# Loading and casting weights in one GpSimd DMA, and three smaller edits, in an attention-plus-FFN layer on eight cores

## The chip, the cores and the metric

The kernel runs on all 8 cores of one Trainium2 chip. Each core does the whole layer for two of the 16 sequences; the cores don't talk to each other. The metric is the device time of the slowest core, in microseconds (us).

## What is computed

For each of the 16 sequences (2048 tokens of 1024 channels, f32), with xn the layer norm of x:

```python
xn = layernorm(x)
q, k, v = xn @ wq.T, xn @ wk.T, xn @ wv.T            # 16 heads of 64
q_mag, k_mag = softplus(q), softplus(k)
q_embed = [q_mag*cos(pos*f), q_mag*sin(pos*f)]       # 128 per head
k_embed = the same for k, with a bias per head added to the angle
attn = softmax(q_embed @ k_embed.T / 8) @ v
ffn: gf = sigmoid of a 3-layer net of mean(xn)
     three times: tf = sigmoid(4-layer gelu net(out)); out += coupling(gf, tf) * twist(out)
return x + attn @ wo.T + ffn
```

The FFN weights are cn_w1 (1024x1024), cn_w2 (1024x512), cn_w3 (512x256), cn_w4 (256x1); those of the small net on the mean are gc_w1, gc_w2 and gc_w3. All inputs are f32 in DRAM; the matrix multiplications run in bf16.

## The kernel before

Every instruction is emitted through one helper, `Prog.emit`, which records what each one reads and writes by string keys and turns that into semaphore waits; the instructions of an engine run in the order of emission. All of them have line 170 in the profile, so groups are told apart by tile names. A DMA is an instruction in the queue of its engine: it holds up everything behind it in that queue until its own waits are met. Before the change every DMA is on the SP queue ("sync") and the GpSimd queue holds nothing but four memsets. All data is tiled to 128 partitions. Where the order of two pieces of work matters, both are Python generators, and `drive` takes so many steps of one, then so many of the other.

The program of a core, in order:

1. Constants, and twelve small weight tiles (w3t, gw2t, w4t, gw3t) through `cast_load`: an f32 DMA into the staging tile xt0 or xt1, and a DVE copy that casts into the bf16 tile. Then a short chain DVE, PE, DVE, ACT, DVE on the head biases, and four small DMAs that spread the result (cbdup, sbdup).
2. Only in the first batch: `gen_prep` transposes the four attention weights. Its 32 blocks (8 each of wq, wk, wv in turn, then 8 of wo) go one after the other, each in four steps: (a) load 128 rows as f32 into prepA or prepB and cast with DVE into wtmp (tile wqt1 for even blocks, wkt1 for odd ones), (b) four PE transposes into ps_w0 and a DVE copy into stg (ke1_0 or ke1_1), (c) the same with ps_w1, (d) store stg to DRAM: one DMA for q, k and v, eight DMAs for wo. While layer norm (`gen_ln`) runs, one step of these goes with two of its own. After it, three go with one step of `gen_projembed(0)`, the projections and embeddings of the first head pair. Its steps: loads (1); q: four chunks of 8 matmuls of 512 columns, copied out of ps_w0 and ps_w1 in turn by ACT, and two softplus steps; k the same; v: four times a matmul chunk and a step of four PE transposes with two DVE copies each; a memset; then eight embedding steps (DVE multiplies with three DMAs for each of the two heads). Only when `gen_prep` has been emitted to its end does attention begin, since `drive` runs both to the end first.
3. `gen_attention` of the 8 head pairs, each beside the projections of the next.
4. `gen_norm` (32 steps: a row of sums by DMA into rcps or rcpsB, two f32 matmuls to spread it over 64 partitions, a DVE multiply), six steps to one of `gen_gc` (the net on the mean). rcpsB lies on the bytes of pt0.
5. `alias_barrier(VIEW_PROJ, VIEW_FFN)`: the FFN's tiles lie on the bytes of the attention tiles, so their first writer waits for the last users of all of those. Then `cast_load` of w1t_k and w2t_k for k = 0 to 7 (512 KB and 256 KB of f32 each), through xt0 and xt1.
6. Four quarters of 512 tokens: `gen_ffn` (four steps to one of `gen_wo`, which does the output projection and stores x + attention to ffn_s), and then `gen_final`: for each of four token blocks load ffn_s, add to stream, store out. The first matmul chunk of the FFN reads all eight w1t_k.

Steps 2 (without `gen_prep`) to 6 are then repeated for the second batch, where `gen_projembed(0)` runs alone.

Of the kernel before, what the change touches and what calls it, by code (L numbers as in the profile page):

```python
# [7 lines left out]
F32 = mybir.dt.float32  # L8
# [177 lines left out]
def build_program(S=2048, BATCH=2, DM=1024, NH=16, dbg=False):  # L186
# [5 lines left out]
    SQC = min(1024, S)  # L192
# [58 lines left out]
    A = nc.alloc_sbuf_tensor  # L251
# [26 lines left out]
    gbf2 = A("gbf2", [128, CK // 4], F32)  # L278
    smallt = A("smallt", [1, 8], F32)
    tmpB = [A(f"tmpB{i}", [64, SQC], BF16) for i in range(2)]  # L280
    rowstg0 = A("rowstg0", [128, SQC], F32)
    woTt = [A(f"woTtp{c}", [128, DM], BF16) for c in range(CK)]
    w3t = [A(f"w3t{k}", [128, DM // 4], BF16) for k in range(4)]
    w4t = [A(f"w4t{k}", [128, 1], BF16) for k in range(2)]
# [7 lines left out]
    xsq = A("xsq", [128, DM], F32)  # L292
# [90 lines left out]
    def dma(queue, dst, src, reads, writes, note="", no_waw=False, **kw):  # L383
        return E(queue, "dma_start", dst, src, reads=reads, writes=writes, dma=True,
                 no_waw=no_waw, note=note, **kw)
# [21 lines left out]
    E("vector", "tensor_scalar", smallt[0:1, 0:2], smallt[0:1, 0:2], 0.5, None, ALU.mult,  # L407
      reads=["smallt"], writes=["smallt"])
    def cast_load(dst_ap, dst_key, src_ap, src_key, width, stg_i):
        stg_k = f"xt{stg_i}"  # L410
        dma("sync", xt[stg_i][:, 0:width], src_ap, reads=[src_key], writes=[stg_k])
        E("vector", "tensor_copy", dst_ap, xt[stg_i][:, 0:width], reads=[stg_k], writes=[dst_key])

    for k in range(4):
        cast_load(w3t[k][:], f"w3t{k}", w3_d[k * 128:(k + 1) * 128, :], "dw3", DM // 4, k % 2)
# [33 lines left out]
    def gen_prep(olap):  # L449
        names = {"wq": wq_d, "wk": wk_d, "wv": wv_d, "wo": wo_d}  # L450
        if olap:
            order = [(w, i) for i in range(CK) for w in ("wq", "wk", "wv")] \
                + [("wo", i) for i in range(CK)]
        else:
            order = [(w, i) for w in ("wq", "wk", "wv", "wo") for i in range(CK)]
        for t, (wname, i) in enumerate(order):
            wd = names[wname]
            if True:
                if olap:
                    wtmp = "wqt1" if t % 2 == 0 else "wkt1"  # L460
                elif S >= DM:
                    wtmp = "qh0_0" if t % 2 == 0 else "qh0_1"
                else:
                    wtmp = "xnb0" if t % 2 == 0 else "xnb1"
                if olap:
                    stg = "ke1_0" if t % 2 == 0 else "ke1_1"
                else:
                    stg = "wqt0" if t % 2 == 0 else "wqt1"
                if t % 2 == 0:
                    if olap:  # L470
                        stage_ap, stage_key = prepA[:, 0:DM], prepA_key
                    else:
                        stage_ap, stage_key = T["tmpe"][:, 0:DM], "tmpe"
                else:
                    stage_ap, stage_key = prepB[:, 0:DM], prepB_key
                dma("sync", stage_ap, wd[i * 128:(i + 1) * 128, :],
                    reads=[f"d{wname}"], writes=[stage_key])
                E("vector", "tensor_copy", T[wtmp][:, 0:DM], stage_ap,
                  reads=[stage_key], writes=[wtmp])
                yield  # L480
                for j2 in range(CK // 4):
                    pw = j2 % 2
                    for jj in range(4):
                        j = j2 * 4 + jj
                        E("tensor", "matmul", ps_w[pw][:, jj * 128:(jj + 1) * 128],
                          T[wtmp][:, j * 128:(j + 1) * 128], ident[:], start=True, stop=True,
                          reads=[wtmp, "consts"], writes=[KW[pw]])
                    E("vector", "tensor_copy", T[stg][:, j2 * 512:(j2 + 1) * 512], ps_w[pw][:, :],
                      reads=[KW[pw]], writes=[stg])
                    yield  # L490
                if wname == "wo":
                    for j in range(CK):
                        dma("sync", wT_s[wname][j][:, i * 128:(i + 1) * 128],
                            T[stg][:, j * 128:(j + 1) * 128],
                            reads=[stg], writes=[f"{wname}Ts{i % 2}"], no_waw=True)
                else:
                    dma("sync", wT_s[wname][i], T[stg][:, 0:DM], reads=[stg],
                        writes=[f"{wname}Ts{i % 2}"], no_waw=True)
                yield
# [16 lines left out]
    for s in range(BATCH):  # L516
# [273 lines left out]
        def gen_norm():  # L790
            E("vector", "reciprocal", rowsums[:, :], rowsums[:, :],
              reads=["rowsums"], writes=["rowsums"])
            for h in range(NH):
                j, hh = h // 2, h % 2
                for sq in range(NSQ):
                    pp = (h * NSQ + sq) % 2
                    lo = hh * 64
                    if pp == 0:
                        rc_ap, rck = rcps[0:1, 0:SQC], "rcps"
                    else:  # L800
                        rc_ap, rck = rcpsB[0:1, 0:SQC], "rcpsB"
                    dma("sync", rc_ap, rowsums[h:h + 1, sq * SQC:(sq + 1) * SQC],
                        reads=["rowsums"], writes=[rck, "pt0", "pt1"] if pp else [rck])
                    for m in range(SQC // MMN):
                        E("tensor", "matmul", ps_s[pp][lo:lo + 64, m * MMN:(m + 1) * MMN],
                          onesf[0:1, 0:64], rc_ap[0:1, m * MMN:(m + 1) * MMN],
                          start=True, stop=True, reads=[rck, "consts"], writes=[KS[pp]])
                    E("vector", "tensor_mul", attn_in[j][lo:lo + 64, sq * SQC:(sq + 1) * SQC],
                      attn_in[j][lo:lo + 64, sq * SQC:(sq + 1) * SQC], ps_s[pp][lo:lo + 64, 0:SQC],
                      reads=[f"attnin{j}", KS[pp]], writes=[f"attnin{j}"])  # L810
                    yield
# [201 lines left out]
        def gen_final(q):  # L1013
            for tq in range(QTB):
                tb = q * QTB + tq
                if SQC >= DM:
                    xb = "xsq" if tq % 2 == 0 else "rowstg0"
                    xb_t = xsq if tq % 2 == 0 else rowstg0
                else:
                    xb = f"xt{tq % 2}"  # L1020
                    xb_t = xt[tq % 2]
                dma("sync", xb_t[:, 0:DM], ffn_s[s, tb * 128:(tb + 1) * 128, :],
                    reads=["partD0", "partD1"], writes=[xb])
                E("vector", "tensor_add", T["stream"][:, tq * DM:(tq + 1) * DM],
                  T["stream"][:, tq * DM:(tq + 1) * DM], xb_t[:, 0:DM],
                  reads=[f"stream{tq}", xb], writes=[f"stream{tq}"])
                dma("sync", out_d[s, tb * 128:(tb + 1) * 128, :],
                    T["stream"][:, tq * DM:(tq + 1) * DM],
                    reads=[f"stream{tq}"], writes=[f"outD{tq}"], no_waw=True)
                yield  # L1030
# [57 lines left out]
```

How the kernel before makes its waits and increments, by code:

```python
            def _run(engine):  # L164
                for op in self.ops[eng_name]:
                    for (sem, val) in op.waits:
                        engine.wait_ge(sem, val)
                    if op.method is None:
                        continue
                    inst = getattr(engine, op.method)(*op.args, **op.kwargs)
                    if op.inc_pos is not None:
                        kind, tgt = op.inc_pos
                        if kind == "D":
                            inst.then_inc(self.dma_slots[tgt], 16)
                        else:
                            inst.then_inc(self.eng_sems[tgt], 1)
```

## Time and profile before

| | us |
|---|---|
| median of 2 runs | 4290.19 |
| lowest, highest | 4256.42, 4323.97 |
| the profiled execution's own time | 4218.98 |
| its span (slowest core, core 1) | 4217.1 |
| spans of the 8 cores | 4193.7 to 4217.1 |

| engine | busy us | share of the span |
|---|---|---|
| PE | 2661.8 | 63% |
| PE weight load | 1087.0 | 26% |
| ACT | 1643.2 | 39% |
| DVE | 1446.5 | 34% |
| GpSimd | 0.2 | 0% |

No engine is busy throughout, and the shares are means over stages of different kinds. A reader should therefore take the span apart by stage: what each stage waits for is told by the timeline and by the waits inside a window. "SPq" in a row is the SP queue issuing DMAs; a row such as "3.64 SPq DMA woT_s<-ke x8" stands for eight issues over 3.64 us. A row of a window has, in this order, the window, its length, the busy time of PE, PE weight load, DVE, ACT and GpSimd (POOL), the granted PE clock as a share of 2.4 GHz, the busy share of the 16 DMA engines and what they moved in GB/s. Matmul durations are modelled, and the pitch from one to the next is what the engine takes.

### The profile page before, as it was taken

Reading aid. Unit: us, or ns where it says so; the run is one execution under the profiler, and the core shown is the slowest. Engines: PE = TensorE matmul, PEld = TensorE weight load, DVE = VectorE, ACT = ScalarE, POOL = GpSimd, SP = SyncE. Lnnn points to the kernel's source line nnn. Section 1 sums busy time; section 2 is a strip of 40 time slices with the busy share of each in tenths; the row PEclk is TensorE's granted clock in tenths of the full one; section 3 lists DMA queues with packets and bytes.
Section 4 is the critical chain, followed back from the end, with each engine's and each line's share of the span. In section 5 each row is a group of like instructions: output and inputs, shape, how many; then the busy total and the mean of one; then the engine's idle time right before and its main releaser. Section 6 shows DMA issues by size and latency. Waiting matters only on the chain.

```text
span 4217.1 us, 35772 instructions; the slowest of 8 cores (4193.7 to 4217.1 us)
## 1 busy us (share of the span) xinstructions
PE 2661.8 (63%) x10486; PEld 1087.0 (26%) x10486; DVE 1446.5 (34%) x2435; ACT 1643.2 (39%) x2082; POOL 0.2 (0%) x4
## 2 busy tenths in 40 slices
PE   0432676776677766675651567777667786667564
PEld 0211232222232213232221222222223221323222
DVE  5334322333322323333326433223332242333333
ACT  2101565665667102221222356666556701222121
POOL 0000000000000000000000000000000000000000
PEclk9855899888888557786775789888889855778677
DMA  5422000110000030211215100011100003021121
GB/s 153 142 90 65 24 14 13 26 26 24 17 11 18 11 117 32 90 48 62 83 47 177 29 24 17 11 26 25 26 17 13 16 12 105 30 80 65 50 86 55
DMA packets 84372, 208.45 MB, mean 49 GB/s; under 512 B 25559, under 2 KB 26584, under 8 KB 84184
## 3 DMA queue, kind: packets, MB, share of 16 engines
q1 hardware_dynamic: 84184, 206.16, 16.3%
q8 instruction: 91, 1.49, 0.1%
q14 instruction: 97, 0.79, 0.1%
HBM read 134.27 MB, written 41.94 MB: 42 GB/s over the span
## 4 chain that ended last, share of the span: by engine, by line
PE 45%; DVE 22%; DMA 14%; issue 11%; ACT 5%; SPq 2%; DVEq 1%; ACTq 0%
PE ps_w L170 23%; PE ps_s L170 14%; PE ps_pv L170 8%; DVE stream L170 6%; DMA xt<-x 3%; ACT pt L170 3%; DMA tmp<-qmag 3%; DVE vp L170 2%; DVE qh L170 2%; DVE ke L170 2%; DMA rowstg<-ffn_s 2%; SPq L170 2%; DMA xt<-cnw 2%; DMA ke<-kmag 1%; DVE tmp L170 1%
## 5 line engine op out<-in xcount | busy, mean ns | idle before, releaser
L170 ACT ACTIVATE pt<-ps_s,cpool 128x1024 bf16<-128x1024 f32 x1024 | 1085.1, 1112 | 883.2 <-PE ps_s L170 879.4
L170 PE MATMUL ps_pv<-pt,vp 128*65 128x512 bf16 x2048 | 665.7, 409 | 287.8 <-DVE tmpB L170 227.2
L170 PE MATMUL ps_s<-qh,ke 128*128 128x512 bf16 x2048 | 667.0, 410 | 102.8 <-ACT pt L170 79.7
L170 PEld LDWEIGHTS ps_pv<-pt,vp 128*65 128x65 bf16 x2048 | 236.9, 118 | 572.5 <-issue 384.1
L170 PEld LDWEIGHTS ps_s<-qh,ke 128*128 128x128 bf16 x2048 | 174.3, 103 | 473.9 <-issue 397.2
L170 ACT ACTIVATE h<-ps_w,b1f 128x512 bf16<-128x512 f32 x192 | 131.9, 687 | 398.9 <-PE ps_w L170 398.9
L170 PE MATMUL ps_w<-ofm,w1t 128*128 128x512 bf16 x1024 | 252.6, 410 | 10.4 <-ACT ofm L170 10.4
L170 ACT CAST ofm<-ps_w 128x128 bf16<-128x128 f32 x256 | 49.8, 280 | 461.5 <-PE ps_w L170 461.4
L170 PE MATMUL ps_w<-ident,sbf 128*128 128x128 bf16 x512 | 64.7, 306 | 246.5 <-DVE sbf L170 246.5
L170 DVE COPY rowstg<-ps_pv 1x1024 f32<-1x1024 f32 x32 | 39.1, 1222 | 452.8 <-PE ps_pv L170 452.5
L170 DVE CAST vp<-ps_w 128x64 bf16<-128x64 f32 x512 | 115.8, 226 | 182.0 <-PE ps_w L170 154.9
L170 PE MATMUL ps_w<-xnfm,wvt 128*128 128x512 bf16 x512 | 169.7, 468 | 5.7 <-DVE ke L170 3.1
L170 PE MATMUL ps_w<-h,w2t 128*128 128x512 bf16 x768 | 171.0, 379 | 0.0
L170 PE MATMUL ps_w<-ident,tmpv 128*128 128x128 bf16 x256 | 57.8, 226 | 178.2 <-DVE vp L170 170.1
L170 PE MATMUL ps_w<-xnfm,w1t 128*128 128x512 bf16 x512 | 122.5, 394 | 61.7 <-DVE w1t L170 61.7
L170 DVE CAST tmpv<-ps_w 128x512 bf16<-128x512 f32 x64 | 44.3, 692 | 321.7 <-PE ps_w L170 321.7
L170 PE MATMUL ps_s<-woTtp,attnin 128*128 128x512 bf16 x512 | 153.1, 453 | 0.0
L170 DVE COPY xsq<-ps_pv 1x1024 f32<-1x1024 f32 x32 | 39.1, 1222 | 327.2 <-PE ps_pv L170 327.2
L170 PE MATMUL ps_w<-xnfm,wqt 128*128 128x512 bf16 x512 | 137.9, 398 | 11.9 <-DMA wqt<-wqT_s 9.3
L170 PEld LDWEIGHTS ps_w<-ofm,w1t 128*128 128x128 bf16 x1024 | 105.5, 104 | 151.3 <-issue 49.7
L170 PE MATMUL ps_s<-rcps,onesf 1*64 1x512 f32 x128 | 116.8, 1064 | 36.2 <-DMA rcps<-rowsums 36.2
L170 PE MATMUL ps_w<-xnfm,wkt 128*128 128x512 bf16 x512 | 135.8, 393 | 5.4 <-DVE ke L170 2.8
(111 smaller groups left out, 2518.3 us busy)
## 6 DMA issues: line engine op xcount, KB each, us to landing
xt<-x SPq DMA_DIRECT2D x128, 512.0 KB, 4.2
ffn_s<-xt SPq DMA_DIRECT2D x32, 512.0 KB, 2.8
out<-stream SPq DMA_DIRECT2D x32, 512.0 KB, 3.0
ke<-kmag SPq DMA_DIRECT2D x32, 256.0 KB, 3.4
qh<-qmag SPq DMA_DIRECT2D x32, 256.0 KB, 3.7
tmp<-qmag SPq DMA_DIRECT2D x32, 256.0 KB, 3.8
xt<-cnw SPq DMA_DIRECT2D x16, 512.0 KB, 3.9
xsq<-ffn_s SPq DMA_DIRECT2D x16, 512.0 KB, 4.0
```

Of the source, the lines that this page charges most:

```text
L170: inst = getattr(engine, op.method)(*op.args, **op.kwargs)
```

## The change

- `cast_load` and step (a) of `gen_prep` become a single DMA on the GpSimd queue that reads f32 from DRAM and writes bf16 into the target tile. The DVE casts and the staging through xt0, xt1, prepA and prepB go. In `gen_prep` the DMA's key is `prepc0` or `prepc1` by the block's parity, beside wtmp.
- In `gen_norm` the matmuls that read rcpsB also declare a read of pt0 and pt1, whose bytes rcpsB shares. Through the barrier of step 5 the FFN's tiles thus wait for these matmuls too.
- `gen_final` stages ffn_s in xt0 and xt1 and no longer in xsq and rowstg0.
- rowstg0 has 65 partitions instead of 128.

```diff
-    rowstg0 = A("rowstg0", [128, SQC], F32)
+    rowstg0 = A("rowstg0", [65, SQC], F32)
...
     def cast_load(dst_ap, dst_key, src_ap, src_key, width, stg_i):
-        stg_k = f"xt{stg_i}"
-        dma("sync", xt[stg_i][:, 0:width], src_ap, reads=[src_key], writes=[stg_k])
-        E("vector", "tensor_copy", dst_ap, xt[stg_i][:, 0:width], reads=[stg_k], writes=[dst_key])
+        dma("gpsimd", dst_ap, src_ap, reads=[src_key], writes=[dst_key])
...
-                if t % 2 == 0:
-                    if olap:
-                        stage_ap, stage_key = prepA[:, 0:DM], prepA_key
-                    else:
-                        stage_ap, stage_key = T["tmpe"][:, 0:DM], "tmpe"
-                else:
-                    stage_ap, stage_key = prepB[:, 0:DM], prepB_key
-                dma("sync", stage_ap, wd[i * 128:(i + 1) * 128, :],
-                    reads=[f"d{wname}"], writes=[stage_key])
-                E("vector", "tensor_copy", T[wtmp][:, 0:DM], stage_ap,
-                  reads=[stage_key], writes=[wtmp])
+                dma("gpsimd", T[wtmp][:, 0:DM], wd[i * 128:(i + 1) * 128, :],
+                    reads=[f"d{wname}"], writes=[f"prepc{t % 2}", wtmp])
...
+                    rrd = [rck, "pt0", "pt1", "consts"] if pp else [rck, "consts"]
                     for m in range(SQC // MMN):
                         E("tensor", "matmul", ps_s[pp][lo:lo + 64, m * MMN:(m + 1) * MMN],
                           onesf[0:1, 0:64], rc_ap[0:1, m * MMN:(m + 1) * MMN],
-                          start=True, stop=True, reads=[rck, "consts"], writes=[KS[pp]])
+                          start=True, stop=True, reads=rrd, writes=[KS[pp]])
...
-                if SQC >= DM:
-                    xb = "xsq" if tq % 2 == 0 else "rowstg0"
-                    xb_t = xsq if tq % 2 == 0 else rowstg0
-                else:
-                    xb = f"xt{tq % 2}"
-                    xb_t = xt[tq % 2]
-                dma("sync", xb_t[:, 0:DM], ffn_s[s, tb * 128:(tb + 1) * 128, :],
+                xb = f"xt{tq % 2}"
+                xb_t = xt[tq % 2]
+                dma("sync", xb_t[:], ffn_s[s, tb * 128:(tb + 1) * 128, :],
                     reads=["partD0", "partD1"], writes=[xb])
```

## Rows read from the trace of the kernel before

**Rows 1.** windows of core 1: length, busy us (instructions) per engine, clock, DMA

```profile
38.70:92.00 53.30, 2.02 (x16) 1.55 (x16) 42.14 (x43) 18.71 (x19) 0.00 (x0) 1.00 0.71 215
...
151.65:294.00 142.35, 59.47 (x248) 25.22 (x248) 43.63 (x88) 13.50 (x16) 0.00 (x0) 0.64 0.30 97
294.00:368.60 74.60, 5.21 (x42) 3.87 (x40) 31.54 (x33) 0.00 (x0) 0.00 (x0) 0.50 0.34 77
...
1526.00:1567.00 41.00, 8.01 (x25) 2.30 (x25) 8.61 (x18) 2.29 (x8) 0.00 (x0) 0.50 0.47 157
```

**Rows 2.** timeline, start: start us, length, engine, operation [idle before <-releaser]

```profile
11.95 0.16 DVE L170 TENSOR_SCALAR smallt<-smallt 1x2 f32<-1x2 f32 x1 [9.97 <-DMA smallt<-ar]
...
30.33 0.18 DVE L170 TENSOR_SCALAR bcl<-pbt 16x64 f32<-16x64 f32 x1
...
38.70 0.99 SPq L170 DMA_DIRECT2D xt<-x  x2
```

**Rows 3.** waits, 151 to 397 us: waiter <- releaser: total us, times, longest

```profile
PE ps_w L170 <- DVE wkt L170: 90.1, 13, 15.8
PE ps_w L170 <- DVE wqt L170: 68.8, 12, 13.3
```

**Rows 4.** timeline, 190 to 199 us, one weight block beside one projection chunk

```profile
190.67 1.01 PE L170 MATMUL ps_w<-ident,wkt 128*128 128x128 bf16 x8 [6.64 <-DVE wkt L170]
191.43 1.49 DVE L170 CAST ke<-ps_w 128x512 bf16<-128x512 f32 x2 [0.91 <-PE ps_w L170]
192.27 3.57 PE L170 MATMUL ps_w<-xnfm,wkt 128*128 128x512 bf16 x8 [0.59 <-DVE ke L170]
...
192.99 0.32 SPq L170 DMA_DIRECT2D wvT_s<-ke  x1
...
193.40 0.39 SPq L170 DMA_DIRECT2D prepA<-wq  x1
...
195.93 0.58 ACT L170 CAST kmag<-ps_w 128x512 bf16<-128x512 f32 x1 [8.31 <-PE ps_w L170]
197.49 0.69 DVE L170 CAST wqt<-prepA 128x1024 bf16<-128x1024 f32 x1 [4.57 <-DMA prepA<-wq]
...
198.44 0.61 PE L170 MATMUL ps_w<-ident,wqt 128*128 128x128 bf16 x8 [2.60 <-DVE wqt L170]
```

**Rows 5.** timeline, one 128-token step of the V transposes

```profile
281.35 0.56 DVE L170 CAST vp<-ps_w 128x64 bf16<-128x64 f32 x2 [0.59 <-PE ps_w L170]
```

**Rows 6.** timeline, the embedding's DMA waits and its longest DVE instruction

```profile
298.75 1.22 DVE L170 TENSOR_TENSOR ke<-ke,T 64x2048 bf16<-64x2048 bf16 x1 [3.03 <-DMA ke<-kmag]
...
312.38 1.22 DVE L170 TENSOR_TENSOR tmp<-tmp,T 64x2048 bf16<-64x2048 bf16 x1 [3.10 <-DMA tmp<-qmag]
...
321.78 2.35 DVE L170 SCALAR_TENSOR_TENSOR qh<-qh,sbdup,tmp 128x2048 bf16<-128x2048 bf16 x1 [0.19 <-DVE tmp L170]
```

**Rows 7.** timeline, the wo blocks, and the first score matmuls of attention

```profile
376.40 3.62 SPq L170 DMA_DIRECT2D woT_s<-ke  x8
...
387.49 3.65 SPq L170 DMA_DIRECT2D woT_s<-ke  x8
...
396.90 1.91 PE L170 MATMUL ps_s<-qh,ke 128*128 128x512 bf16 x4
```

**Rows 8.** timeline, the FFN weights of the first batch

```profile
1511.70 3.61 PE L170 MATMUL ps_s<-rcpsB,onesf 1*64 1x512 f32 x4
...
1530.89 0.69 DVE L170 CAST w1t<-xt 128x1024 bf16<-128x1024 f32 x1 [0.44 <-issue]
...
1536.12 0.69 DVE L170 CAST w1t<-xt 128x1024 bf16<-128x1024 f32 x1 [1.04 <-DMA xt<-cnw]
...
1567.52 2.72 PE L170 MATMUL ps_w<-xnfm,w1t 128*128 128x512 bf16 x6 [4.41 <-DVE w1t L170]
```

**Rows 9.** waits, 3518 to 3562 us, the same place in the second batch

```profile
PE ps_w L170 <- DVE w1t L170: 31.0, 7, 4.6
```

**Rows 10.** timeline, between two quarters of the FFN

```profile
1726.25 1.23 DVE L170 TENSOR_TENSOR stream<-stream,rowstg 128x1024 f32<-128x1024 f32 x1 [4.80 <-DMA rowstg<-ffn_s]
```

More of the change, by code:

```diff
@@ L1015, in gen_final @@
                 tb = q * QTB + tq
-                if SQC >= DM:
-                    xb = "xsq" if tq % 2 == 0 else "rowstg0"
-                    xb_t = xsq if tq % 2 == 0 else rowstg0
-                else:
-                    xb = f"xt{tq % 2}"
-                    xb_t = xt[tq % 2]
-                dma("sync", xb_t[:, 0:DM], ffn_s[s, tb * 128:(tb + 1) * 128, :],
+                xb = f"xt{tq % 2}"
+                xb_t = xt[tq % 2]
+                dma("sync", xb_t[:], ffn_s[s, tb * 128:(tb + 1) * 128, :],
                     reads=["partD0", "partD1"], writes=[xb])
                 E("vector", "tensor_add", T["stream"][:, tq * DM:(tq + 1) * DM],
-                  T["stream"][:, tq * DM:(tq + 1) * DM], xb_t[:, 0:DM],
+                  T["stream"][:, tq * DM:(tq + 1) * DM], xb_t[:],
                   reads=[f"stream{tq}", xb], writes=[f"stream{tq}"])
```

## The prediction

> **What bounds the kernel now.** The page's shares (no engine above 63%) say that the answer lies in the stages, so I cut the span at the places where the timeline changes its pattern and read the windows first [rows 1]. The reader is to see that the stretch from 151.65 to 368.6 us has hardly any work for its length: 142.35 us with 59.5 us of PE and 43.6 us of DVE, then 74.60 us with 5.2 and 31.5 us. Attention (from 396.90, [rows 7]) can't start before `gen_prep` is through, so these 245 us lie on the path of the end. The waits say what they are: PE waits 90.1 + 68.8 = 158.9 us for the DVE casts into wkt and wqt [rows 3], that is for weight blocks. The timeline shows the chain of one block [rows 4]: store issued at 192.99, the next load only then at 193.40 (the SP queue is in order, so a load can't pass the store ahead of it), cast at 197.49, transposes at 198.44. Load, cast and handoff are 5.0 us in which only a projection chunk can run beside it. The other two places are the 20 us at the very start [rows 2] and the wait for w1t in both batches [rows 8, 9]. Attention, norm and the quarters of the FFN hold none of the edited instructions that end a wait, except `gen_final`.
>
> **The start.** The twelve `cast_load` pairs keep DVE from the bias chain: bcl runs at 30.33, though its last forerunner in DVE's order, smallt, is at 11.95 (0.16 long) and pbt has landed long before [rows 2]. Behind the chain SP issues the first x load at 38.70. With the casts gone bcl follows smallt at once, at 12.2. The chain from bcl to the first x load, 8.4 us, stays. **Gain 18.1 us.** It is certain as long as the twelve GpSimd loads land before the FFN.
>
> **Layer norm, 38.7 to 151.6.** In its first pass DVE is busy 42.14 of 53.30 us [rows 1], so each cast (0.69, [rows 4]) that goes is time: about 2 casts there and 4 in the second pass. 6 x 0.69 = 4.1; I take **3**. Bounds 0 and 6.
>
> **Preparation beside projections, 151.65 to 294.** Seventeen blocks and 22 rounds of `drive` (three steps of `gen_prep`, one of the projection). After the change a load is held back by one thing, the transposes of the block two before it, which have read the same wtmp. So it is issued more than a block's time ahead, and any load that takes less than about 10 us is hidden. What is left is the chain over the two PSUM banks, priced from [rows 4]. Transposes to the first copy 0.76, copy 0.69, to the chunk 0.15: 1.60. Chunk to ACT's copy 3.66, that copy 0.58, back to PE 0.15: 4.39. A round with a matmul chunk alternates the banks, and four of them (three blocks) come to 21.6 us if I walk them in order (chunk starts at 1.60, 6.5, 11.4 and 18.2), where three blocks now take 3 x 7.5 = 22.5. There the load was hidden beside the chunk all along, and little is won. The four softplus rounds keep PE and DVE for 2.3 us or less instead of 5.6, and ACT for 4.4 per pair: q and k take 25.6 us each (51.2 in all, where the trace has 72). The eight V rounds: a chunk as above with a DVE copy behind it, then four token steps at 1.14 each (0.56 busy, 0.59 idle [rows 5]), 24.9 us for four rounds, 50 in all, where the trace has 62. Memset and the rest 2 instead of 8. Sum 103 instead of 142. A chain walked forgets handoffs, so I take **35** of the 39. Bounds: 15 (only the rounds without a matmul shrink) and 55 (the clock, below).
>
> **Embedding and the wo blocks, 294 to 396.9: 103 us.** Eight embedding steps hold about 21 us of DVE (eight multiplies of 1.22 and the 0.74 + 2.35 pair for each head), three DMA waits of 3 to 4 us [rows 6], and the copies of six blocks (1.49 each, [rows 4]), 9 us. That is 42. New in the way: embedding DMAs queue on SP behind the eight stores of a wo block (3.62, [rows 7]), three times, up to 6 with the stores' traffic; I add 8. Then blocks 30 and 31 of wo: now 11.1 us each (376.40 to 387.49, [rows 7]), afterwards bound by SP's 3.65 for eight stores, and the scores of attention wait only for their transposes, another 3. In sum 53 instead of 103: **gain 50**. Bounds 35 (each embedding DMA is late by a whole set of stores) and 58.
>
> **The FFN weights, twice.** Now w1t_0 to w1t_7 come at 5.12 us a pair (1531.6 to 1567.4, [rows 8]), and the first matmul chunk ends with the last of them; PE waits 31 us in the second batch as well [rows 9]. After the change GpSimd may start when the barrier is met, with the last rcpsB matmul, 1511.70 + 3.61 = 1515.3: the edit in `gen_norm` moves this by nothing in practice, as attention's other tiles were free before. The first tile is there at about 1519.5, the eighth seven pairs later. No row shows a casting DMA or one of GpSimd's. From below: the DMA engines moved 215 GB/s at a busy share of 0.71, that is 303 GB/s, and a pair is 786 KB: 2.6 us. From above, the pair as it goes today, 5.12. I take the middle, 3.9, since loads of the same queue will now overlap but the way of the cast is unknown: ready at 1547, **gain 20 in each batch, 40**. Bounds 11 and 29 each. It turns into a loss above 6.8 us a pair. After this, PE has its 1532.5 (gate net and one wo half) as the next floor, not reached.
>
> The Trainium skill ("DMA: Bandwidth & Descriptors", section Anatomy of one DMA) gives a GpSimd DMA 2.0 us plus its bytes at 436 GB/s, an estimate of 3.2 us for 512 KB if it is counted by the bytes read. By that the loads of `gen_prep` stay hidden as in my sum, and the trace of before has no such DMA to agree or not.
>
> **What costs nothing.** `gen_final` stages in xt0 and xt1. Its first load waits for the landed stores of ffn_s anyway, and those are the last users of xt0 and xt1; the later ones stand in SP's order behind the store of the block before, and DVE waits 4.80 us for each as now [rows 10]. The x loads of the next quarter stand behind the last store too. If the cover is gone, it is at most that 4.80 once in each of 8 quarters, 38 us. rowstg0 has nothing to do with time.
>
> **The sum.** 18 + 3 + 35 + 50 + 40 = 146 us, against the profiled execution of 4219: 4073, or 0.965. That execution is the fastest of the three I have; the two timed runs are at 4256 and 4324, their median of 4290 is 71 above. I lay the ratio on the mean of the two lower ones (4238): **4090 us**.
>
> **Rivals.** (1) *The clock comes back.* From 151 to 294 PE was granted 0.64 of 2.4 GHz and 0.50 behind it [rows 1]; the chunk of [rows 4] took 3.57 us at 1.2 GHz. With its waits closed PE is busier, and if it holds 2.4 GHz, ten of the twelve chunks win up to 1.8 us each (half of 3.57), 18 in all: 4073 on the same scale. Against it: the same chunks sit beside copies that don't shrink. (2) *Casting DMAs are slow.* If a 512 KB load takes over 5 us of the engines, the weight stages gain nothing or lose: at 8 us a pair they lose 9 each, and the sum is 106 - 18 = 88, at 4150. (3) *The other side, slower than before*: the same mechanism taken further. The rest of the sum is 106 us; the weight stages eat it up when each loses 53, at 6.8 + 53 / 7 = 14.4 us a pair, and slower by over 2% from about 20 us. Then a 512 KB load takes 10 to 13 us, and the hiding in `gen_prep` breaks as well: 4240 to 4350. For it speaks only that no row excludes it. (4) *GpSimd is held up by DVE while it makes the descriptors.* The longest DVE instruction is 2.35 us [rows 6]; if each of the 26 loads left in `gen_prep` waits one out in the open, that is 61 us and 4150. Against it: each load has a whole block's time of slack, and in the weight stages DVE stands nearly still (8.61 us busy of 41, mostly the casts that go [rows 1]). (5) *Nothing comes of it*: attention starts earlier but the edits' stages are replaced by waits of the same length; it needs a load of over 14 us, and is inside (3).
>
> The Trainium skill speaks for (4): "SBUF — State Buffer", section Who interferes with whom, has DVE copies, casts and tensor_scalar in their two-port modes lock GpSimd out of the port through which it writes DMA descriptors, and the page's section "A bandwidth-pool intuition that's wrong" has a DMA go from 0.62 to 3.1 us by it. No row of before can show it, since GpSimd issues no DMA there.
>
> **How the numbers follow.** The forecast (gain 105 to 175) 0.60, (1) 0.12, (2) 0.13, (4) 0.07, (3) 0.05, a term sized wrong in a way I don't see 0.03. On the scale of 4219 to 4256 the forecast and (1) reach from 4219 - 190 to 4256 - 105, 4030 to 4150; (2) and (4) add up to 4180. Range 4025 to 4180, which leaves out 2 in 10. What can be told from no change is about 2%, 84 us. Faster by more: the forecast and (1), 0.72, with a bit more than half of (2) and (4), 0.12: 0.84. Within 2%: 0.11. Slower: 0.05.
>
> **What would show it.** First x load at 20.6 instead of 38.70. First score matmul of attention at 396.9 - 106 = 291 (280 to 310). PE's waits in the preparation no longer name wqt and wkt. Blocks of wo under 5 us apart. The wait for w1t below 15 us per batch, with w1t_7 there some 31 us after the last rcpsB matmul. Wrong it is if a GpSimd load of 512 KB takes over 7 us from issue to landing, if the issue of a load on GpSimd waits for something else than the transposes, or if the quarters of the FFN (1567 on) grow by 5 us each.

## The result, and the profile after

| | before | after |
|---|---|---|
| median, us | 4302.18 | 4231.08 |
| runs: number, lowest to highest | 10, 4217.03 to 4410.81 | 11, 4079.59 to 4272.93 |
| the profiled execution's own time | 4218.98 | 4081.55 |
| its span | 4217.1 (core 1) | 4079.9 (core 7) |

The changed kernel is faster: ratio 0.9655, 95% interval 0.9593 to 0.9718. In most of the runs behind the two medians one die was disturbed, so the ratio goes by undisturbed runs and not by the medians. On the profiled execution's 4219 it means 4073; the profiled span fell by 137.2 us, from 4217.1 to 4079.9.

I cut both traces at the same events: first x load issued, first projection loads (wqt<-wqT_s), first embedding DMA (ke<-kmag), first score matmul, end of the last rcpsB matmul, first FFN chunk that runs through. First the windows of the changed kernel, core 7 (columns as in [rows 1]):

```profile
30.81:149.74 118.93, 24.99 (x184) 16.96 (x184) 75.02 (x133) 31.25 (x83) 3.69 (x7) 1.00 0.62 172
149.74:248.39 98.65, 54.72 (x240) 23.29 (x240) 31.95 (x70) 13.54 (x16) 8.44 (x16) 0.74 0.46 87
248.39:305.45 57.06, 9.16 (x64) 5.62 (x65) 29.31 (x30) 0.00 (x0) 3.17 (x6) 0.50 0.52 100
305.45:1424.40 1118.95, 829.05 (x2973) 308.79 (x2972) 361.94 (x484) 624.88 (x624) 0.00 (x0) 0.85 0.08 20
```

| stage (slowest core of each) | before | after | gain | predicted |
|---|---|---|---|---|
| up to the first x load | 38.70 | 30.81 | 7.9 | 18 |
| layer norm | 111.2 | 118.9 | -7.7 | 3 |
| preparation beside projections | 145.9 | 98.65 | 47.2 | 35 |
| embedding, wo blocks | 101.1 | 57.06 | 44.0 | 50 |
| attention and norm, batch 1 | 1118.4 | 1118.95 | -0.5 | 0 |
| norm's end to FFN in flow, batch 1 | 52.2 | 32.4 | 19.8 | 20 |
| the same, batch 2 | 51.9 | 27.4 | 24.5 | 20 |
| in sum | | | 135.2 | 146 |

The remaining 2.0 of the 137.2 us lie in the quarters of the FFN and in the rest of the second batch (the first quarter takes 153.39 us where it took 154.41). The medians over the eight cores tell the same with other cores on both sides: start 39.2 to 29.5, layer norm 112.8 to 117.2, preparation 145.8 to 95.2, embedding 98.8 to 55.7, first score matmul 397.0 to 298.0.

The start, timeline of the changed kernel, beside [rows 2]:

```profile
7.92 0.64 POOL L170 DMA_DIRECT2D wqt<-wq  x1
...
8.92 5.08 SPq L170 DMA_DIRECT2D gbf<-gcb  x2
...
19.17 0.22 SPq L170 DMA_DIRECT2D smallt<-ar  x1
...
20.54 0.18 DVE L170 TENSOR_SCALAR bcl<-pbt 16x64 f32<-16x64 f32 x1
...
24.24 4.18 SPq L170 DMA_DIRECT2D cbdup<-cbv  x2
```

No cast stands before bcl any more: it runs right behind the DVE instruction on smallt, 1.4 us after SP has issued smallt's last DMA. But that DMA is issued at 19.17, where it was at 10.69. By 7.92 GpSimd has issued all twelve small loads, a 512 KB block follows, and SP's small DMAs in front of smallt take longer: the two of gbf 5.08 us to issue, where they took 1.54.

Preparation and wo blocks, timeline of the changed kernel, beside [rows 4] and [rows 6, 7]:

```profile
239.60 0.53 POOL L170 DMA_DIRECT2D wkt<-wv  x1 [5.06 <-PE ps_w L170]
...
243.90 1.01 PE L170 MATMUL ps_w<-ident,wqt 128*128 128x128 bf16 x8 [0.88 <-DVE vp L170]
...
288.80 1.22 DVE L170 TENSOR_TENSOR tmp<-tmp,T 64x2048 bf16<-64x2048 bf16 x1 [8.90 <-DMA tmp<-qmag]
...
292.62 19.78 SPq L170 DMA_DIRECT2D woT_s<-ke  x40
...
303.44 1.49 DVE L170 CAST ke<-ps_w 128x512 bf16<-128x512 f32 x2 [2.35 <-DMA woT_s<-ke]
...
305.45 1.91 PE L170 MATMUL ps_s<-qh,ke 128*128 128x512 bf16 x4
...
315.49 1.87 PE L170 MATMUL ps_w<-xnfm,wqt 128*128 128x512 bf16 x4 [8.12 <-DMA wqt<-wqT_s]
```

A load now waits for the transposes of the block two before it and for nothing else (239.60), and the transposes no longer wait 2.60 or 6.64 us for a cast (243.90: 0.88, and for a copy out of PSUM). Behind them SP has become the queue that is waited for: an embedding multiply waits 8.90 us for its DMA where it waited 3.10, the wo blocks come at the pace of their eight stores (19.78 us for forty, about 4 us per block), and forty of those stand in front of the projection loads of the next head pair (8.12).

The waits of the changed kernel between 149 and 306 us (columns as in [rows 3]), and of its queues from the page: packets, MB, share of the time of 16 engines:

```profile
PE ps_w L170 <- DVE ke L170: 54.6, 26, 11.3
...
PE ps_w L170 <- DMA wqt<-wk: 5.2, 1, 5.2
PE ps_w L170 <- DMA wqt<-wo: 3.3, 1, 3.3
...
PE ps_w L170 <- DMA wqt<-wq: 1.1, 1, 1.1
```

```profile
q1 hardware_dynamic: 73240, 175.74, 14.2%
q0 software_dynamic: 10944, 15.21, 2.7%
```

PE waited 158.9 us for the casts into wkt and wqt [rows 3]. It now waits 9.6 us for the weight blocks' loads themselves, in three places; the longest wait that is left, 54.6 us, is for DVE's copies out of PSUM (the tile ke).

The weights of the second batch, timeline of the changed kernel, beside [rows 8, 9]:

```profile
3392.44 3.61 PE L170 MATMUL ps_s<-rcpsB,onesf 1*64 1x512 f32 x4
...
3397.20 0.53 POOL L170 DMA_DIRECT2D w1t<-cnw  x1 [1963.33 <-issue]
...
3404.98 0.67 POOL L170 DMA_DIRECT2D w2t<-cnw  x1
...
3423.43 8.20 PE L170 MATMUL ps_w<-xnfm,w1t 128*128 128x512 bf16 x25 [4.33 <-DMA w1t<-cnw]
```

All sixteen loads are issued between 3397.20 and 3405.65, half a microsecond apart, 1.2 us after the norm's end (3396.05). PE runs through 26.2 us after the first issue, when the last w1t tile is there. (The 1963.33 <-issue in the first row only says that GpSimd had nothing to do since the first batch.)

### The profile page after: what moved, and what is told of

It reads as the page before. It is cut to its first block, busy times and chain, and to the rows that moved or that the text cites. A ratio compares the mean times of both kernels' runs of the same rounds, so it can differ in the third digit from the quotient of the medians.

```text
span 4079.9 us, 35741 instructions; the slowest of 8 cores (4055.6 to 4079.9 us)
## 1 busy us (share of the span) xinstructions
PE 2651.9 (65%) x10486; PEld 1083.9 (27%) x10486; DVE 1403.5 (34%) x2359; ACT 1646.6 (40%) x2082; POOL 40.5 (1%) x80
## 3 DMA queue, kind: packets, MB, share of 16 engines
q1 hardware_dynamic: 73240, 175.74, 14.2%
q0 software_dynamic: 10944, 15.21, 2.7%
## 4 chain that ended last, share of the span: by engine, by line
PE 46%; DVE 22%; DMA 12%; issue 11%; ACT 5%; SPq 1%; DVEq 1%; POOL 0%; ACTq 0%; POOLq 0%
PE ps_w L170 24%; PE ps_s L170 14%; PE ps_pv L170 8%; DVE stream L170 6%; DMA xt<-x 4%; ACT pt L170 3%; DMA xt<-ffn_s 3%; DMA tmp<-qmag 3%; DVE vp L170 2%; DVE qh L170 2%; DVE ke L170 1%; SPq L170 1%; DMA ke<-kmag 1%; DVE tmp L170 1%; DMA w1t<-cnw 1%
## 5 line engine op out<-in xcount | busy, mean ns | idle before, releaser
L170 PE MATMUL ps_w<-ident,xnb 128*128 128x128 bf16 x256 | 33.0, 305 | 176.9 <-DVE xnb L170 171.0
L170 DVE TENSOR_TENSOR xt<-ps_s,xt 128x1024 f32<-128x1024 f32 x32 | 39.1, 1222 | 278.7 <-PE ps_s L170 265.4
```

What stands on the lines that cost most here:

```text
L170: inst = getattr(engine, op.method)(*op.args, **op.kwargs)
```

## The experiments

All are edits of the changed kernel, unless it says otherwise. In the table the second column is the time of one profiled execution, and each number behind it the median over its eight cores; the norm's end is that of the last rcpsB matmul.

| kernel | profiled execution | first x load | layer norm | prep. | embed. + wo | first score matmul | norm's end to first gelu, batch 1 / 2 |
|---|---|---|---|---|---|---|---|
| before | 4219.0 | 39.2 | 112.8 | 145.8 | 98.8 | 397.0 | 53.6 / 51.9 |
| after | 4081.6 | 29.5 | 117.2 | 95.2 | 55.7 | 298.0 | 34.1 / 29.4 |
| e1_only_prep | 4131.3 | 45.0 | 116.0 | 96.9 | 54.7 | 312.5 | 53.7 / 52.8 |
| e2_queue_only | 4095.4 | 28.6 | 114.2 | 100.0 | 57.7 | 300.5 | 35.3 / 29.4 |
| e3_wait_smallt | 4071.9 | 27.7 | 117.1 | 94.9 | 55.1 | 294.7 | 34.2 / 29.9 |
| e4_ln_sp | 4094.7 | 24.4 | 115.7 | 95.3 | 55.4 | 292.1 | 33.8 / 25.4 |
| e5_queue_late | 4105.5 | 28.4 | 118.7 | 105.4 | 63.8 | 316.4 | 36.6 / 29.9 |
| e6_w1_first | 4108.5 | 29.6 | 116.3 | 95.5 | 55.9 | 298.4 | 32.0 / 22.6 |
| e7_hold_all | 4091.4 | 21.6 | 123.3 | 95.9 | 55.5 | 295.3 | 34.5 / 29.4 |
| e8_dve_copies | 4102.0 | 29.7 | 116.6 | 96.1 | 55.9 | 298.0 | 36.4 / 30.7 |
| e9_combined | 4084.4 | 21.1 | 119.5 | 95.5 | 55.6 | 291.0 | 25.1 / 21.9 |
| e10_final_norm | 4221.3 | 40.1 | 112.6 | 144.6 | 99.0 | 396.1 | 54.0 / 51.8 |
| e11_act_queue | 4127.5 | 24.4 | 128.4 | 129.1 | 60.0 | 341.9 | 34.2 / 29.4 |

How far such a median moves by itself is told by the kernels that leave a stage unedited: 94.9 to 96.9 for the preparation (after, e1, e3, e4, e6 to e8), 116.3 to 117.2 for the layer norm (after, e3, e6, e8), 33.8 to 36.6 and 25.4 to 29.9 for the last column (after, e2 to e5, e7, e11). The times of whole executions scatter by more than most of these experiments are worth (e9's profiled one took 4084.4 us, another 4053.4), so small effects are read from the stages, and the spans that were expected to within a few us are neither borne out nor refuted.

### The parts taken apart: `cast_load` as before, and the three small edits alone

```diff
 def cast_load(dst_ap, dst_key, src_ap, src_key, width, stg_i):
-    dma("gpsimd", dst_ap, src_ap, reads=[src_key], writes=[dst_key])
+    stg_k = f"xt{stg_i}"
+    dma("sync", xt[stg_i][:, 0:width], src_ap, reads=[src_key], writes=[stg_k])
+    E("vector", "tensor_copy", dst_ap, xt[stg_i][:, 0:width], ...)
```

> The changed kernel with cast_load as it was (SP load to xt0/xt1, DVE cast): only the attention weight blocks of gen_prep come by casting GpSimd DMAs. My sum by places: the FFN weight waits return (20 + 24 us, the first FFN chunk running through some 52 us after the last rcpsB matmul in both batches), the start stays at 38.7 us for the first x load, preparation keeps its gain of 91 us less the 8 of layer norm. Span about 4135. Rival (the small constants, not gen_prep's loads, cost layer norm its 8 us): layer norm from first x load to the projection loads back at 111 us and span about 4127.

Measured: 4131.3 us. Preparation and embedding stay at 96.9 and 54.7, and the wait before the FFN is back in full, 53.7 and 52.8. The first x load came at 45.0 and not at the 39.2 of before: the chain of twelve SP loads and DVE casts now runs beside the 512 KB loads that GpSimd has issued. The rival is out: with the small weights back on SP the layer norm takes 116.0, near the 117.2 of the changed kernel and not the 112.8 of before, so it is the loads of the preparation that lengthen it.

The other way round, the kernel before with nothing but the edits to `gen_final`, `gen_norm` and rowstg0:

> The kernel before with only the edits in gen_final, in gen_norm and to rowstg0: all loads by SP, staged and cast as before. I costed these at nothing: span 4205 to 4230, and the quarters of the FFN as before. If the shared xt0 and xt1 cost the 4.8 us of a load in each of eight quarters, it is 4250 or more.

Measured: 4221.3 us beside 4219.0, and no stage differs from before by more than 1.2 us. No cost and no gain of these edits can be seen.

### Is it the queue or the cast that goes?

e2 keeps staging and DVE cast of the preparation, but loads on the GpSimd queue. The staging tile is its own, so the load may be as early as in the changed kernel or earlier:

```diff
-    dma("gpsimd", T[wtmp][:, 0:DM], wd[...], writes=[f"prepc{t % 2}", wtmp])
+    dma("gpsimd", stage_ap, wd[...], writes=[f"prepc{t % 2}", stage_key])
+    E("vector", "tensor_copy", T[wtmp][:, 0:DM], stage_ap, ...)
```

> The changed kernel, but gen_prep's load is a plain f32 DMA on the GpSimd queue into prepA/prepB, followed by the DVE cast into wtmp as before: only the queue differs from before there. If the gain in the preparation comes from the load no longer standing behind the store on SP, the stretch from the projection loads to the first score matmul stays near 156 us (at most 175: 25 blocks with a 0.69 us cast each) against 247 before. If it comes from the cast that DVE no longer does, the stretch goes back above 210 us.

e5 is e2 with the load also waiting for the transposes of the block two before it, that is, timed as in the changed kernel but without the cast in the DMA:

```diff
-        writes=[f"prepc{t % 2}", stage_key])
+        writes=[f"prepc{t % 2}", stage_key, wtmp])
```

> As e2_queue_only, but the plain f32 load on the GpSimd queue also waits for the transposes of the block two before, as the casting load of the changed kernel does. If casting itself makes the x loads of layer norm late, the waits for them stay at the 14 us of e2 (median of the cores; 20 in the changed kernel). If the time at which the load is issued does it, they go to about 20 and layer norm to 119 or more (its six DVE casts are back).

Measured: e2 4095.4 us, e5 4105.5 us. Their windows from the first projection loads to the first embedding DMA, and from there to the first score matmul, e2 and then e5:

```profile
142.72:243.03 100.31, 49.63 (x236) 22.77 (x240) 41.91 (x87) 13.50 (x16) 8.44 (x16) 0.70 0.43 135
243.03:300.59 57.56, 8.10 (x65) 6.42 (x67) 34.40 (x38) 0.00 (x0) 3.16 (x6) 0.50 0.46 122
```

```profile
146.13:251.46 105.33, 53.47 (x240) 23.23 (x240) 41.45 (x85) 13.51 (x16) 11.30 (x16) 0.74 0.41 125
251.46:316.04 64.58, 7.89 (x65) 6.26 (x66) 34.55 (x39) 0.00 (x0) 3.16 (x6) 0.50 0.48 112
```

By the medians, preparation and embedding take 244.6 us before, 157.7 in e2, 150.9 after. So 87 of the 94 us come from the queue alone, although DVE still does every cast (41.91 us busy in e2's first window, 31.95 after); 7 come from the cast that goes. At the timing of e5 the same cast is worth 18 us (169.2), since there nothing is staged ahead and load and cast stand one behind the other. This holds for the preparation. For the FFN weights no run takes the queue, the two staging tiles and the cast apart: e1 shows only that their gain goes when all three come back.

The third queue, ACT's, with e2's edit:

> As e2_queue_only, but gen_prep's plain f32 load is issued on the ACT queue instead of GpSimd's. If what counts is only that the load leaves the SP queue, the stretch from the projection loads to the first score matmul stays near the 158 us of e2. If it counts that the new queue has nothing else to wait for, the loads stand behind ACT's copies out of PSUM and the softplus: 170 to 200 us, and layer norm, where ACT squares in order, longer than the 114 us of e2.

Measured: 4127.5 us; preparation and embedding 189.1, layer norm 128.4. The timeline of e11 shows why:

```profile
200.29 0.59 ACT L170 CAST kmag<-ps_w 128x512 bf16<-128x512 f32 x1 [4.37 <-PE ps_w L170]
...
200.42 0.33 ACTq L170 DMA_DIRECT2D prepB<-wk  x1
...
204.28 0.69 DVE L170 CAST wkt<-prepB 128x1024 bf16<-128x1024 f32 x1 [6.17 <-DMA prepB<-wk]
```

The load is issued right behind ACT's copy, which had waited 4.37 us for PE. The staging tile was free, its last cast had ended at 189.93; the load stood in ACT's order, as it stood in SP's before. ACT's queue gives 56 of GpSimd's 87 us in these two stages, and the layer norm takes back 15.6 of them. What GpSimd's queue has over it is that nothing else is in it.

### The start and the layer norm

```diff
-    dma("gpsimd", dst_ap, src_ap, reads=[src_key], writes=[dst_key])
+    extra = ["smallt"] if src_key in ("dw3", "dg2", "dw4", "dg3") else []
+    dma("gpsimd", dst_ap, src_ap, reads=[src_key] + extra, writes=[dst_key])
```

> The changed kernel, the twelve small casting loads (and so all behind them on the GpSimd queue) wait for the DVE instruction on smallt. If the casting DMAs crowd the constants' DMAs at the start, SP issues the first x load at 21 to 24 us instead of 30.8 and the span falls by 6 to 10, to about 4072. If the constants are slow for another reason, it stays at 30 or moves later.

Measured: 4071.9 us, first x load 27.7. Holding the twelve loads until smallt won 1.8 us where 6 to 10 were expected. The medians show both halves of it: smallt's last DMA is issued at 11.5 again (18.1 in the changed kernel, 11.2 before), but the chain from bcl to the first x load takes 14.9 us instead of 10.1, as the loads now run beside the cbdup and sbdup DMAs. That the time came out at the 4072 expected is chance: at the first score matmul only 3.3 us are won. The next one takes the seven preparation loads (with their casts) that fall into the layer norm back to SP and DVE:

```diff
+    if t < 7:
+        ... dma("sync", stage_ap, ...); E("vector", "tensor_copy", T[wtmp], stage_ap)
+    else:
         dma("gpsimd", T[wtmp][:, 0:DM], wd[...], ...)
```

> The changed kernel, but blocks 0 to 6 of gen_prep, those beside layer norm, are loaded and cast as before (SP, f32 staging, DVE); the rest by GpSimd. If layer norm lost its 8 us because a casting load issued ahead of an x load holds that up, the time from first x load to projection loads falls from 118.9 back to 111 or 112 and the span to about 4073. If the loss has another cause (the shifted order of the start), it stays at 117 or more, and the added casts make it 119 to 121.

Measured: first x load 24.4, layer norm 115.7, between the two numbers of the expectation; what it is made of comes below. And the last one emits the twelve `cast_load` after the sbdup DMAs and lets them wait for these:

```diff
+    extra = ["sbdup"] if src_key in ("dw3", "dg2", "dw4", "dg3") else []
...
     dma("sync", sbdup[64:128, :], ttv[:], reads=["ttv"], writes=["sbdup"])
+    (the twelve cast_load calls, moved here from the top)
```

> The changed kernel, the twelve small casting loads (and with them everything on the GpSimd queue) wait for the last sbdup DMA. If nothing but the casting loads slows the start, SP issues the first x load at 20.6 to 22 us, as my prediction had it (29.5 in the changed kernel by the median of the cores, 27.7 when they waited for smallt, 24.4 with only the small ones). The loads then fall into layer norm: its length rises by 0 to 4 us. First score matmul 290 to 294 instead of 298.

Measured: the first x load at 21.6, as my prediction had it, but the layer norm takes 123.3, and 6.1 of the 7.9 us are gone again, where 0 to 4 were expected. The timeline of e7:

```profile
22.12 26.97 SPq L170 DMA_DIRECT2D xt<-x  x8
...
23.86 0.67 POOL L170 DMA_DIRECT2D w3t<-cnw  x1 [23.16 <-DMA sbdup<-ttv]
...
34.87 1.22 DVE L170 TENSOR_REDUCE mstat<-xt 128x1 f32<-128x1024 f32 x1 [2.81 <-DMA xt<-x]
...
40.44 1.22 DVE L170 TENSOR_REDUCE mstat<-xt 128x1 f32<-128x1024 f32 x1 [3.08 <-DMA xt<-x]
```

The loads of x have moved forward beside the weights, and DVE waits about 3 us for a tile. Over the layer norm DVE waits for x loads, as the median of the cores, 14.2 us before, 20.0 after, 13.0 in e4, 14.2 in e2, 17.2 in e5 and 24.0 in e7. From before to after DVE's layer norm thus has 5.8 us more of waiting for x and 3.7 more for the transposes (xnfm, 16.6 to 20.3), while its busy time falls by 3.0 (78.0 to 75.0): that is where the 4.4 us come from. The waits for the transposes are 20.3 in every kernel whose casts are gone from this stage, and 16.6 to 17.8 in those that have them (before, e2, e4, e5): the time of the dropped casts comes back as waiting for PE. As to the waits for x, the moment of the load matters: e2 and e5 differ in it alone, and e5's layer norm is 4.5 us longer (118.7 against 114.2), 3.0 of them waits for x. Whether casting in the DMA adds to these waits isn't shown: e5's 17.2 lies between the 14 and the 20 of its expectation, and the waits scatter from 18.7 to 24.4 over kernels with the same layer norm (e6 to e3). In e4 the added waits are gone, and what its layer norm keeps over that of before (2.9 us) is 1.4 more of busy DVE, as two more casts fall into the stretch, and 1.4 of waiting for a weight block in prepA. (All of these are medians of the cores for the stretch of the layer norm; a median of parts doesn't add up to the last tenth.)

### The FFN weights

```diff
-    for k in range(CK): cast_load(w1t_k); cast_load(w2t_k)
+    for k in range(CK): cast_load(w1t_k)
+    for k in range(CK): cast_load(w2t_k)
```

> The changed kernel, all eight w1t loads issued before the eight of w2t. If the DMA engines' throughput sets when w1t_7 lands, and not a fixed latency, the FFN runs through earlier: in the second batch by some 6 us, up to the PE floor (gate net and wo half, about 19 us after the last rcpsB matmul instead of 27), in the first by up to 7, less if woTt holds it. Span about 4068. If the loads only pay latency side by side, nothing moves: 4080.

Measured: norm's end to first gelu 32.0 and 22.6, 2.1 and 6.8 less than after. Timeline of core 5, first e6, then the changed kernel:

```profile
3382.11 3.61 PE L170 MATMUL ps_s<-rcpsB,onesf 1*64 1x512 f32 x4
...
3386.88 4.24 POOL L170 DMA_DIRECT2D w1t<-cnw  x8 [1960.10 <-issue]
...
3406.21 8.29 PE L170 MATMUL ps_w<-xnfm,w1t 128*128 128x512 bf16 x32
```

```profile
3382.21 3.61 PE L170 MATMUL ps_s<-rcpsB,onesf 1*64 1x512 f32 x4
...
3410.55 7.24 PE L170 MATMUL ps_w<-xnfm,w1t 128*128 128x512 bf16 x25 [2.57 <-DMA w1t<-cnw]
```

What is asked for first is there first: by the medians the last w1t tile lands 21.9 and 19.5 us after the first issue, where it took 31.6 and 26.7. In the second batch PE doesn't wait for w1t at all any more (3406.21), so there the gate net (with a wait of 4.71 us for a load of its own, gcw) and the wo half in front of the FFN set the start, 20.5 us behind the norm on this core. In the first batch less is won, because there the eight woTt loads share the engines; PE waits 4.8 us for woTtp on this core.

The next one is for rival (4), GpSimd held up by DVE: ten DVE copies of 128x1024 f32 (extra work, on a tile that is free) right where GpSimd issues its sixteen loads:

```diff
+    if h == NH - 1 and sq == NSQ - 1:
+        for _ in range(10):
+            E("vector", "tensor_copy", xsq[:], xsq[:], reads=["xsq"], writes=["xsq"])
```

> The changed kernel with ten extra DVE copies of a 128x1024 f32 tile onto itself, SBUF to SBUF, behind the last multiply of the norm, so that they run while GpSimd issues the sixteen weight loads. If DVE locks GpSimd out while it makes descriptors, the pitch of those issues goes from 0.52 us to 1 us or more during the copies and w1t_7 lands 4 us or more later than 27 us after the last rcpsB matmul. If it doesn't, the pitch stays at 0.52 and only DVE's own chain can be late.

Measured, timeline of the first batch:

```profile
1420.66 7.87 DVE L170 COPY xsq<-xsq 128x1024 f32<-128x1024 f32 x10
...
1422.26 0.81 POOL L170 DMA_DIRECT2D w2t<-cnw  x1
1423.06 0.81 POOL L170 DMA_DIRECT2D w1t<-cnw  x1
...
1428.64 0.54 POOL L170 DMA_DIRECT2D w2t<-cnw  x1
1429.16 0.55 POOL L170 DMA_DIRECT2D w1t<-cnw  x1
```

While the copies run, GpSimd issues one load per 0.80 us, one to each copy (7.87 us / 10 = 0.79); as soon as they end, one per 0.52 us again. So DVE does hold GpSimd up: the sixteen issues take 10.4 and 10.8 us instead of 7.8 (medians). What that costs the stage isn't clear of the scatter: 36.4 and 30.7 us, where kernels without the copies have up to 36.6 and 29.9. The 4 us or more that were expected aren't there, since even 0.80 per load is far faster than the engines move it (3.0 us a pair, below).

The Trainium skill ("SBUF — State Buffer", section Who interferes with whom) says that such DVE copies lock GpSimd out while it writes descriptors; the trace of e8 agrees, with 0.52 against 0.80 us per load.

### A combination

e9 has the edits of e4, e6 and e7, and loads woTt already behind the first head pair of the attention instead of at the FFN's start:

```diff
+    if s == 0 and j == 0:      # in the attention loop
+        for c in range(CK): dma("sync", woTt[c][:], wT_s["wo"][c], ...)
```

> The changed kernel with what the runs so far point to: blocks 0 to 6 of gen_prep by SP with staging and cast (292 us to the first score matmul in e4, 298 in the changed kernel), the twelve small casting loads held until the last sbdup DMA (first x load at 21.6), w1t before w2t (-7 us in the second batch), and the woTt loads moved from behind the norm to behind the first head pair (the first batch's weight stage from 34 to some 23 us after the norm). Sum 6 to 9 + 7 + 11: 24 to 27 us below the changed kernel, span about 4055 and a ratio to the kernel before of 0.960. If the shorter start is eaten by layer norm as in e7, it is 18 us and 4062.

Measured: ratio to before 0.9601, interval 0.9566 to 0.9637; lowest run 4053.4 us. Timeline of core 5, first batch:

```profile
1412.42 3.61 PE L170 MATMUL ps_s<-rcpsB,onesf 1*64 1x512 f32 x4
...
1417.01 4.22 POOL L170 DMA_DIRECT2D w1t<-cnw  x8 [1128.20 <-PE ps_s L170]
...
1438.88 3.37 PE L170 MATMUL ps_w<-xnfm,w1t 128*128 128x512 bf16 x12
```

The first batch is now nearly as short as the second (25.1 and 21.9, from 34.1 and 29.4). Against e6, which has the same order of loads, the first batch gains 6.9 us and the second 0.7, which bears out that the woTt loads held the first. In sum the medians give 6.1 us up to the end of the layer norm, 9.0 and 7.5 at the weights: 22.6 us, 0.5% of the time, as the ratios 0.9655 and 0.9601 have it. That is under the 24 to 27 expected, because here too the shorter start was in part eaten by the layer norm (119.5, where e4 has 115.7). The two ratios are from separate sets of runs and their intervals overlap, so that e9 beats the changed kernel rests on the stages more than on the ratios.

## Why the prediction was right

The forecast was 4090 us (4073 on the profiled scale) and a ratio of 0.965; measured is 0.9655. The mechanism that carries most of it was the one named: the loads no longer stand behind the stores in SP's order (87 us by e2). That the sum came out so close is in part luck: three terms were too high by 26.8 us together (start, layer norm, embedding), and two too low by 16.5 (preparation, FFN weights).

- **The start, 18 forecast, 7.9 measured (9.7 by the medians).** The first half of the step held: with the casts gone bcl follows smallt at once. The half that failed was the time of smallt, set at 12, and that of the chain from bcl to the first x load, set to stay at 8.4: I took SP's small DMAs for untouched, and with twelve small casting loads and two of 512 KB issued by 9.1 us smallt's issue came at 19.17 and the chain took 10.3 us. That it was these loads is shown by e7 (all of them held back: smallt issued at 11.9, first x load at 21.6). The small and the large ones have about equal parts: by the medians smallt is issued at 11.2 before, 14.7 with only the small ones (e4), 15.0 with only the large ones (e1) and 18.1 with both.
- **Layer norm, 3 forecast, -7.7 measured (-4.4 by the medians).** The sign was wrong. The casts did go (DVE is busy 3.0 us less), but that each cast that goes is time won failed: DVE now waits 3.7 us longer for the transposes. And the step didn't count what the new loads do to those beside them: DVE waits 5.8 us longer for x. The DMA share of 0.71 in [rows 1] was the warning; a stage whose engines of transfer are that full isn't priced by DVE alone.
- **Preparation, 35 forecast, 47.2 measured.** The walk gave 39, of which I had struck off 4 for forgotten handoffs. There were none to forget. Another 3.5 us are a matter of ends: by the ends of the table the stage took 145.9 us before, not 142.35. And the walk itself was 4.4 us too slow, 103 for what took 98.65. Its q and k part holds (51.2 walked; 50.8 from the first projection loads at 149.74 to the first V chunk at 200.50), its V part doesn't: from one V chunk to the next the trace has 10.9 to 11.7 us where the walk has 12.45. The prediction's split of the time before was off as well: its 72 us for q and k are 82.0 in the trace (151.65 to the first V chunk at 233.69), its 62 and 8 for V, memset and the rest 60.3 together. So q and k gave more than it said, and the rest less. The clock has a part in this: the twelve projection chunks took 37.6 us on core 7 where they took 40.0 on core 1 before, and by the medians 33.6 instead of 40.0; two to six of a core's twelve took about 1.89 us, half of the 3.57 of [rows 4], where none to two did.
- **Embedding and wo blocks, 50 forecast, 44.0 measured.** Embedding DMAs behind the stores were named, but sized too low, at 8 for the stage: DVE's four waits for them are 5.58, 5.58, 3.70 and 8.90 us, 23.8 together, where before there were 7.6 (3.03, 3.10 and 1.46). Blocks of wo follow each other by 3.8 to 4.6 us at the end, bound by SP, as forecast. Not seen was the next one in line behind those forty stores, 8.12 us of wait for wqt; attention made it good again (1118.95 against 1118.4).
- **FFN weights, 20 in each batch forecast, 19.8 and 24.5 measured.** I had taken 3.9 us a pair between 2.6 and 5.12. In the second batch the last w1t tile came 26.2 us after the first issue; with some 5 for the first load, as one takes alone, an estimate is 21 / 7 = 3.0 us a pair, nearer the lower bound. The window shows DMA engines 0.95 busy, with sixteen casting loads and SP's loads of x side by side (the 202 GB/s count the bytes written, and a casting load reads twice as many):

```profile
3396.00:3424.00 28.00, 13.62 (x42) 4.67 (x42) 5.58 (x9) 3.14 (x8) 8.45 (x16) 0.62 0.95 202
```

  The first batch has the woTt loads on top, which the step left out (e9 shows them). That in the changed kernel the stage ends when w1t is there, and not before, is shown by e6.
- **The free edits** cost nothing that can be seen: e10.
- **The tells.** First score matmul 305.45 on the slowest core, 298.0 by the medians, inside 280 to 310 though not at 291. First x load at 20.6: wrong. Waits for w1t: 3.9 and 6.2 us in the two batches, under 15; w1t_7 is there 32.6 and 27.9 us after the norm's end (medians), 31 forecast. The quarters of the FFN didn't grow. The prediction gave a load of over 7 us from issue to landing as a sign of its being wrong. The preparation's loads land in 4.7 us (median of the 256 on all cores; 19 take over 7, up to 11.8), which is more than the 3.2 that the prediction's estimate gave; in the batch of sixteen w1t's take 13.6. The sign was badly put: what matters there is the pace and not the single load.

**The rivals.** (1), the clock: the granted clock went from 0.65 to 0.74 in the preparation, but the chunks gave 2.4 us on the slowest cores and 6.4 by the medians, not 18. (2) and (3), slow casting loads: out. A casting load costs the engines about the time of the bytes that it reads. The queue of e2's page holds the same loads with the preparation's uncast:

```profile
q0 software_dynamic: 10944, 23.60, 2.6%
```

That is 23.60 MB in 2.6% where the changed kernel had 15.21 MB in 2.7%. Both read 30.4 MB (twice 15.21, as every load there halves its bytes); over 0.027 x 4080 = 110 us that is 276 GB/s, near the 303 of SP's queue. (4), GpSimd held up by DVE: the mechanism is there (e8), but nothing of its price shows in the sum, as the argument of a whole block's slack had it. (5) is out with (3).

## What to carry to other kernels

A load that waits in a queue behind stores or copies that it has nothing to do with is worth more than the cast behind it: moving it to an empty queue gave 87 us in the preparation here, dropping the cast 7. When loads are moved forward, look at what they now run beside: small DMAs in front of a chain and loads of a stage whose DMA engines are already 0.7 busy pay for it, and here, of the 21 us forecast for start and layer norm, 0.2 was left (5.3 by the medians). Issue loads in the order in which their tiles are first read; that alone gave 2 and 7 us.

## What the runs showed of the hardware

- GpSimd issues a casting load of 128 rows every 0.52 us. Beside f32 copies on DVE of 0.79 us it issues one to each copy, every 0.80 us.
- A casting DMA takes the engines about as long as a plain one of the bytes read (2.7% against 2.6% of the span). From issue to landing a casting load of 512 KB took 4.7 us, a plain one on the same queue 4.3 in e2 (medians over the eight cores).
- Loads on GpSimd's queue slow SP's small DMAs beside them. The issue of the two of gbf takes 1.0 us before, 2.8 with twelve casting loads of 128 KB or less in flight (e4), 3.6 with those of 512 KB (e1) and 5.1 with both (medians); it is 5.0 if the 512 KB ones are plain (e2). The chain from bcl to the first x load takes 10.1 us instead of 8.4; it stays at 8.4 where the 512 KB loads are plain (e2, e5) or absent (e4).
- The moment of a load matters to those beside it: issued later, the same loads lengthened the layer norm from 114.2 to 118.7 us (e2, e5).
- Something that stays open: between 149.74 and 172.00 us the profile gives a clock of 0.93, nearer 2.4 GHz than 1.2, and yet the chunks of eight matmuls take 3.46 to 3.62 us there, as at 1.2 GHz in [rows 4]. So whether the clock came back is better read from the chunks than from the share.

```profile
149.74:172.00 22.26, 14.99 (x48) 5.45 (x49) 2.77 (x4) 1.76 (x3) 1.05 (x2) 0.93 0.41 92
```

```profile
162.49 3.46 PE L170 MATMUL ps_w<-xnfm,wqt 128*128 128x512 bf16 x8
...
189.20 1.89 PE L170 MATMUL ps_w<-xnfm,wkt 128*128 128x512 bf16 x8
```
